# Layer norm statistics: six one-column operations moved from VectorE to GpSimd in a three-stage kernel on eight cores

## The chip, the cores and the metric

One Trainium2 chip, all 8 of its cores. Each core runs the same program on its own half of one of the four batches; no core waits for another. The metric is device time in microseconds (us) of the slowest core, from one launch.

Engines: PE is TensorE (matmuls), DVE is VectorE, ACT is ScalarE, POOL is GpSimd, SP issues DMAs only. ACT also issues DMAs. Each engine runs its instructions strictly in the order in which the program lists them; a waiting instruction holds everything behind it on its engine.

## The reference

For x of shape (4, 8192, 1024) in f32, four residual blocks:

```python
def _layernorm(x, axis=-1, eps=1e-5):
    m = jnp.mean(x, axis=axis, keepdims=True)
    v = jnp.var(x, axis=axis, keepdims=True)
    return (x - m) / jnp.sqrt(v + eps)
...
    x = x + _L0_attn_a_ref(_layernorm(x, axis=-1), ...)
    x = x + _L0_ffn_ref(_layernorm(x, axis=-1), ...)
    x = x + _L0_attn_b_ref(_layernorm(x, axis=-1), ...)
    x = x + _L0_ffn_ref(_layernorm(x, axis=-1), ...)
```

The first block is a linear recurrence written with a cumulative sum along the sequence (softplus, exp, projections by 1024x1024 weights). The second and the fourth multiply by a 1024x1024 weight plus a low-rank part and add a bias. The third is single-head attention over the whole sequence of 8192 with q, k and v of width 1024. Ahead of each stands a layer norm without gain or bias, and those four layer norms are what the change touches.

## The kernel before

A core holds 64 tiles of 128 rows by 1024 columns. Three stages follow each other, with a barrier of all engines between them.

**Stage 1** (`p1A`, `p1B`, 64 tiles, about 190 to 1590 us of the profile). `p1A(i)` loads a tile of x, normalises it with `ln`, transposes it on PE (L187) and copies it out of PSUM (L409). `p1B(i)` makes three products of 16 matmuls each (L420, L434, L461); DVE adds a bias (L427), ACT makes the softplus (L440, L442), POOL makes two products (L450, L454), PE sums them over the rows. The loop writes `p1B(i)`, then `p1A(i + 3)`. The statistics of tile i + 3 wait for POOL's L454 of tile i, since both use the same buffer of xn_bf; on PE the transposes of tile i + 3 stand ahead of the products of tile i + 1.

**Stage 2** (`p2A`, `p2B`, `p2C`, 64 tiles, about 1700 to 4085 us). `p2A(i)` finishes the first block: POOL makes L640 and L657 from the loaded delta, PE does the cumulative sum (L646, L651), ACT an exponential (L660), DVE L662, POOL L666 and L669, DVE L671, POOL L675, whose result is x1. `p2B(i)` normalises x1 with `ln`, transposes it, has ACT copy it (L690), runs 16 matmuls (L697), DVE adds the bias (L704), POOL the residual (L707), giving x2. `p2C(i)` normalises x2 with `ln` and stores it, and for the first 32 tiles stores x2 as well. The loop's order is:

```python
            for i in range(NT):
                p2C(i)
                if i + 3 < NT:
                    p2loads(i + 3)
                    p2A(i + 3)
                if i + 1 < NT:
                    p2B(i + 1)
```

So POOL's queue holds, tile after tile, L707 | L640, L657, L666, L669, L675 | L707, and the two layer norms of a trip lie at the two bars, on DVE and ACT.

**Stage 3** (about 4085 us to the end). The queries of the core's 32 own tiles are made first. Four rounds follow; each makes keys and values of 16 tiles and runs all 32 query tiles against them (`qS`: scores L898, row maximum L906, exponential L933; `qB`: transposes L965; `qC`: product with v L989, carried sum L1003). In the last round alone, `qC` goes on for each of the 32 tiles with the division (L1015, L1018), `ln`, transposes, the copy L1031, 16 matmuls L1038, L1045 on DVE and the last addition L1050 on POOL.

**The layer norm** (`ln`, L191 to L216) is called once per tile in stage 1, twice in stage 2 and once per query tile in the last round: 64 + 128 + 32 = 224 times. DVE sums the row (L192), ACT sums the squares (L194), and then a string of operations on single columns, 128x1, of a small tile of statistics: L197 minus mean, L199 mean square, L201 square of the mean, L203 variance, L205 plus epsilon, L207 reciprocal, all on DVE; L209 square root on ACT; L211 on DVE; and L213 on ACT, which writes the normalised tile.

The order of the work is written by hand. `Sched.add` puts an instruction at the end of its engine's list, with its waits ahead of it. On DVE, ACT and POOL each instruction also waits for the semaphore of the one before it on its own engine, so no two of an engine overlap. The memory of the kernel and its DMAs are not touched by the change.

Of the kernel before, what the change touches and what calls it, by code (L numbers as in the profile page):

```python
# [76 lines left out]
def build(phases=3, dbg=False, cut=None):  # L77
# [46 lines left out]
    sch = Sched()  # L124
# [36 lines left out]
    s_cst = C(nc.sbuf_tensor("s_cst", [128, 4], F32))  # L161
# [29 lines left out]
    def ln(xin, xn_bf, stats, w_x):  # L191
        mv = sch.add("vector", lambda e: e.reduce_sum(stats[:, 0:1], xin[:, :], AX), w_x,  # L192
                     inc=("v", 1))
        msq = sch.add("scalar", lambda e: e.activation(s_sqscr[:, :], xin[:, :], AF.Square,  # L194
                                                       accum_out=stats[:, 1:2]), w_x,
                      inc=("s", 1))
        sch.add("vector", lambda e: e.tensor_mul(stats[:, 2:3], stats[:, 0:1], s_cst[:, 0:1]),  # L197
                (VM(mv),), inc=("v", 1))
        sch.add("vector", lambda e: e.tensor_mul(stats[:, 3:4], stats[:, 1:2], s_cst[:, 1:2]),  # L199
                (SM(msq),), inc=("v", 1))  # L200
        sch.add("vector", lambda e: e.tensor_mul(stats[:, 4:5], stats[:, 2:3], stats[:, 2:3]),  # L201
                inc=("v", 1))
        sch.add("vector", lambda e: e.tensor_sub(stats[:, 5:6], stats[:, 3:4], stats[:, 4:5]),  # L203
                inc=("v", 1))
        sch.add("vector", lambda e: e.tensor_add(stats[:, 6:7], stats[:, 5:6], s_cst[:, 2:3]),  # L205
                inc=("v", 1))
        mv3 = sch.add("vector", lambda e: e.reciprocal(stats[:, 7:8], stats[:, 6:7]),  # L207
                      inc=("v", 1))
        ms3 = sch.add("scalar", lambda e: e.activation(stats[:, 8:9], stats[:, 7:8], AF.Sqrt),  # L209
                      (VM(mv3),), inc=("s", 1))  # L210
        mv4 = sch.add("vector", lambda e: e.tensor_mul(stats[:, 9:10], stats[:, 2:3],  # L211
                                                       stats[:, 8:9]), (SM(ms3),), inc=("v", 1))
        mxn = sch.add("scalar", lambda e: e.activation(xn_bf[:, :], xin[:, :], AF.Identity,  # L213
                                                       bias=stats[:, 9:10], scale=stats[:, 8:9]),
                      (VM(mv4),), inc=("s", 1))
        return mxn  # L216

    wtmp_prev = {0: None, 1: None}
# [39 lines left out]
    try:  # L258
# [34 lines left out]
        for n in range(2):  # L293
# [3 lines left out]
                inc=("t", 1) if n == 1 else None)  # L297
# [3 lines left out]
        for n in range(2):  # L301
# [3 lines left out]
                inc=("t", 1) if n == 1 else None)  # L305
# [4 lines left out]
        for mch in range(8):  # L310
# [4 lines left out]
            for n in range(2):  # L315
# [5 lines left out]
                    inc=("t", 1) if n == 1 else None)  # L321
# [7 lines left out]
        for mch in range(8):  # L329
            mml = None  # L330
            for n in range(2):
                for k in range(8):
# [7 lines left out]
                        inc=("t", 1) if (n == 1 and k == 7) else None)  # L340
# [40 lines left out]
        if phases >= 1:  # L381
# [118 lines left out]
            for i in range(NT):  # L500
                p1B(i)
                if i + 3 < NT:
# [21 lines left out]
                          inc=("v", 1))  # L524
# [3 lines left out]
            for n in range(2):  # L528
# [5 lines left out]
                          inc=("v", 1))  # L534
# [9 lines left out]
            for n in range(2):  # L544
# [27 lines left out]
            for n in range(2):  # L572
# [5 lines left out]
                            inc=("v", 1))  # L578
            mub_ = None
            for n in range(2):  # L580
# [5 lines left out]
                            inc=("v", 1))  # L586
# [164 lines left out]
        if phases >= 3:  # L751
# [36 lines left out]
            for g in range(8):  # L788
                pg = g % 2
                mev = prep_group(range(4 * g, 4 * g + 4), pg)  # L790
                for c in range(8):
                    half = c % 2
                    mq = None
                    for k in range(8):
# [6 lines left out]
                            inc=("t", 1) if k == 7 else None)  # L801
# [33 lines left out]
            for r in range(KR):  # L835
                sch.barrier()
                for gg in range(4):
                    pg = (8 + r * 4 + gg) % 2
                    mev = prep_group(range(16 * r + 4 * gg, 16 * r + 4 * gg + 4), pg)
                    for c in range(8):  # L840
                        half = c % 2
                        mq = None
                        for k in range(8):
# [6 lines left out]
                                inc=("t", 1) if k == 7 else None)  # L850
# [6 lines left out]
                    for t in range(4):  # L857
                        mv = None
                        for n in range(2):
                            for k in range(8):  # L860
# [7 lines left out]
                                    inc=("t", 1) if (n == 1 and k == 7) else None)  # L868
# [325 lines left out]
```

How the kernel before makes its waits and increments, by code:

```python
        def f(eng):  # L1094
            for item in sch.prog[name]:
                if item[0] == "w":
                    eng.wait_ge(sems[item[1]], item[2])
                else:
                    _, fn, inc = item
                    ins = fn(eng)
                    if inc is not None:
                        ins.then_inc(sems[inc[0]], inc[1])
```

## Time and profile before

| what | value |
| --- | --- |
| two timed runs | 7904.24 and 8106.61 us |
| their median | 8005.43 us |
| the profiled execution | 7995.44 us |
| its span, slowest core (core 5) | 7993.0 us |
| spans of the eight cores | 7902.8 to 7993.0 us |
| busy PE / DVE / ACT / POOL | 57% / 25% / 29% / 17% of the span |

The span runs from the first to the last instruction of a core; 2.4 us of the execution lie outside it. The busy shares are means over three stages that have different limits: POOL is busy for 41.91 of 110 us in stage 2 (2000 to 2110 us) and hardly at all in stage 3. PE's granted clock moves between 1.2 and 2.4 GHz, and a matmul's length with it. All rows below are of core 5.

### The profile page before, as it was taken

To read this page: it belongs to the slowest core of one execution; us is meant where nothing else is said; L and a number is where in the kernel's file an instruction comes from. 1 tells how busy PE (TensorE), PEld (TensorE's weight loads), DVE (VectorE), ACT (ScalarE), POOL (GpSimd) and SP (SyncE) were. 2 spreads that over 40 slices of the span, in tenths; PEclk is the share of its full clock that TensorE was granted. 3 is DMA by queue.
4 is the path that set the end of the run, shared out by engine and by line. 5 is a ranking of instruction groups with operands and counts; after the bars stand their busy time and mean duration, and the time that the engine had idled before them with its cause. 6 is when DMAs were issued, how large, how long until landed. Compare 5 with 4: busy or idle time off the path is not lost.

```text
span 7993.0 us, 64715 instructions; the slowest of 8 cores (7902.8 to 7993.0 us)
## 1 busy us (share of the span) xinstructions
PE 4578.3 (57%) x20288; PEld 2000.9 (25%) x20288; DVE 2020.4 (25%) x3640; ACT 2319.2 (29%) x3522; POOL 1324.0 (17%) x614
## 2 busy tenths in 40 slices
PE   3666666612222222222257899799799975555555
PEld 1222222200000000000023444344344432222222
DVE  1222222213333333333310222133132212222222
ACT  0333333302222222222233343234233212222222
POOL 1222222233333333333310000000000000000000
PEclk8888888855555555555578999999998777777677
DMA  4111111131111111111112011122122101111110
GB/s 125 71 71 71 71 71 72 66 116 59 63 67 59 63 65 46 48 54 48 46 49 59 32 53 53 33 93 86 35 80 74 67 31 44 40 44 40 44 40 29
DMA packets 183205, 475.76 MB, mean 60 GB/s; under 512 B 51149, under 2 KB 51278, under 8 KB 182868
## 3 DMA queue, kind: packets, MB, share of 16 engines
q1 hardware_dynamic: 98740, 295.19, 11.5%
q10 hardware_dynamic: 84128, 176.45, 5.7%
q8 instruction: 167, 2.74, 0.1%
q14 instruction: 170, 1.39, 0.1%
HBM read 295.12 MB, written 176.42 MB: 59 GB/s over the span
## 4 chain that ended last, share of the span: by engine, by line
PE 47%; ACT 16%; DVE 16%; POOL 10%; issue 5%; DMA 3%; ACTq 1%; DVEq 1%; POOLq 0%; SPq 0%
PE PC L989 13%; PE PA L898 6%; PE PB L898 6%; PE PB L697 5%; PE PA L420 4%; DVE st L192 3%; PE PA L844 3%; PE PB L861 3%; ACT L209 2%; PE PT L187 2%; PE PC L1038 2%; DVE st L199 2%; DVE st L197 2%; POOL p2F L666 2%; POOL p2D L669 2%
## 5 line engine op out<-in xcount | busy, mean ns | idle before, releaser
L989 PE MATMUL PC<-v_res,pt_sb 128*128 128x512 bf16 x4096 | 1027.9, 415 | 284.6 <-ACT pt_sb L976 278.8
L187 PE MATMUL PT<-s_id,xn2b 128*128 128x128 bf16 x512 | 64.7, 306 | 1273.2 <-ACT xn2b L213 1273.2
L1050 POOL TENSOR_TENSOR s_out<-zs,x3b 128x1024 f32<-128x1024 f32 x32 | 75.0, 2343 | 3833.5 <-DVE zs L1045 3833.5
L989 PEld LDWEIGHTS PC<-v_res,pt_sb 128*128 128x128 bf16 x4096 | 424.1, 105 | 835.1 <-issue 525.1
L898 PE MATMUL PA<-kT_res,qT_t 128*128 128x512 bf16 x2048 | 499.3, 400 | 42.7 <-ACT P_bf L933 22.4
L898 PE MATMUL PB<-kT_res,qT_t 128*128 128x512 bf16 x2048 | 483.4, 391 | 0.0
L697 PE MATMUL PB<-W_eff,xn2T 128*128 128x512 bf16 x1024 | 386.6, 561 | 88.4 <-ACT xn2T L690 88.4
L209 ACT ACT_TABLE_LOAD x154 | 197.6, 1283 | 742.8 <-DVE st L207 742.8
L187 PEld LDWEIGHTS PT<-s_id,xn2b 128*128 128x128 bf16 x512 | 49.5, 137 | 1328.6 <-issue 1328.6
L450 POOL TENSOR_TENSOR g_bf<-delta_f,s_B1bc 128x1024 bf16<-128x1024 f32 x64 | 150.3, 2348 | 1151.9 <-ACT delta_f L442 1151.9
L420 PE MATMUL PA<-W_dd,xnT 128*128 128x512 bf16 x1024 | 330.8, 494 | 0.0
L707 POOL TENSOR_TENSOR p2H<-p2G,p2F 128x1024 f32<-128x1024 f32 x64 | 149.6, 2337 | 950.7 <-DVE p2G L704 950.7
L869 DVE TENSOR_TENSOR v_res<-PB,s_bvbc 128x1024 bf16<-128x1024 f32 x64 | 78.4, 1225 | 854.2 <-PE PB L861 854.2
L898 PEld LDWEIGHTS PA<-kT_res,qT_t 128*128 128x128 bf16 x2048 | 208.2, 102 | 313.5 <-issue 131.8
L861 PE MATMUL PB<-WvT,xg3T 128*128 128x512 bf16 x1024 | 243.3, 393 | 71.0 <-DVE v_res L869 71.0
L844 PE MATMUL PA<-xg3T,WkT 128*128 128x512 bf16 x1024 | 264.2, 427 | 24.8 <-ACT xg3T L781 24.8
L898 PEld LDWEIGHTS PB<-kT_res,qT_t 128*128 128x128 bf16 x2048 | 205.1, 100 | 257.1 <-issue 66.4
L194 ACT ACTIVATE s_sqscr<-p2H 128x1024 bf16<-128x1024 f32 x64 | 67.6, 1057 | 659.3 <-POOL p2H L707 659.3
L187 PE MATMUL PT<-s_id,xn_bf 128*128 128x128 bf16 x512 | 64.7, 306 | 336.5 <-ACT xn_bf L213 336.5
L1003 DVE SCALAR_TENSOR_TENSOR zs<-zl,pstat,PC 128x1024 f32<-128x1024 f32 x96 | 122.9, 1280 | 525.4 <-PE PC L989 525.4
L906 DVE TENSOR_REDUCE cmax<-PB 128x1 f32<-128x512 f32 x256 | 177.1, 692 | 284.9 <-PE PB L898 284.9
L704 DVE TENSOR_TENSOR p2G<-PB,s_bfbc 128x1024 f32<-128x1024 f32 x64 | 78.4, 1224 | 641.4 <-PE PB L697 641.4
(167 smaller groups left out, 7104.8 us busy)
## 6 DMA issues: line engine op xcount, KB each, us to landing
sc_z<-zs ACTq DMA_DIRECT2D x96, 512.0 KB, 5.0
zl<-sc_z SPq DMA_DIRECT2D x96, 512.0 KB, 4.9
xb<-x SPq DMA_DIRECT2D x64, 512.0 KB, 3.9
sc_delta<-delta_f ACTq DMA_DIRECT2D x64, 512.0 KB, 2.6
sc_res<-res_f ACTq DMA_DIRECT2D x64, 512.0 KB, 2.6
p2A<-x SPq DMA_DIRECT2D x64, 512.0 KB, 4.1
p2B<-sc_delta SPq DMA_DIRECT2D x64, 512.0 KB, 4.5
p2C<-sc_res SPq DMA_DIRECT2D x64, 512.0 KB, 5.3
```

What stands on the lines that cost most here:

```text
L187: e.transpose(o, i_, s_id[:, :]),
L192: mv = sch.add("vector", lambda e: e.reduce_sum(stats[:, 0:1], xin[:, :], AX), w_x, inc=("v", 1))
L197: sch.add("vector", lambda e: e.tensor_mul(stats[:, 2:3], stats[:, 0:1], s_cst[:, 0:1]), (VM(mv),), inc=("v", 1))
L199: sch.add("vector", lambda e: e.tensor_mul(stats[:, 3:4], stats[:, 1:2], s_cst[:, 1:2]), (SM(msq),), inc=("v", 1))
L209: ms3 = sch.add("scalar", lambda e: e.activation(stats[:, 8:9], stats[:, 7:8], AF.Sqrt), (VM(mv3),), inc=("s", 1))
L420: mdp = sch.add("tensor", lambda e, nn=n, kk=k, qq=q3: e.matmul(PA[:, nn * 512:(nn + 1) * 512], xnT[qq][:, kk, :], W_dd[:, kk * 1024 + nn ...
L697: mf1 = sch.add("tensor", lambda e, nn=n, kk=k, pp=p: e.matmul(PB[:, nn * 512:(nn + 1) * 512], xn2T[pp][:, kk, :], W_eff[:, kk * 1024 + nn ...
L844: mq = sch.add("tensor", lambda e, cc=c, kk=k, hh=half, pp=pg: e.matmul(PA[:, hh * 512:(hh + 1) * 512], WkT[:, kk * 1024 + cc * 128: kk * ...
L861: mv = sch.add("tensor", lambda e, nn=n, kk=k, tt=t, pp=pg: e.matmul(PB[:, nn * 512:(nn + 1) * 512], xg3T[pp][:, kk, tt * 128:(tt + 1) * 128],
L898: e.matmul(o[:, of:of + 512], qT_t[pp][:, cc, :], kT_res[:, cc, nn * 512:(nn + 1) * 512], start=(cc == 0), stop=(cc == 7)),
L906: mrx = sch.add("vector", lambda e, nn=n, o=ps_, of=off: e.reduce_max(cmax[:, nn:nn + 1], o[:, of:of + 512], AX), (TM(msmm),), inc=("v", 1))
L989: mpv = sch.add("tensor", lambda e, jj=j, nn=n, pp=p: e.matmul(PC[:, nn * 512:(nn + 1) * 512], pt_sb[pp][:, jj, :], v_res[:, jj * 1024 + n ...
```

## The change

Six of the nine small operations of `ln` go from DVE to POOL: L197, L199, L201, L203, L205 and L211. They keep their operands, their types and their places in the program. The reciprocal L207 stays on DVE and now waits for POOL's L205; L213 on ACT now waits for POOL's L211. The row sum, the squares and the square root are as they were. Nothing else in the program differs.

```diff
-        sch.add("vector", lambda e: e.tensor_mul(stats[:, 2:3], stats[:, 0:1], s_cst[:, 0:1]),
-                (VM(mv),), inc=("v", 1))
-        sch.add("vector", lambda e: e.tensor_mul(stats[:, 3:4], stats[:, 1:2], s_cst[:, 1:2]),
-                (SM(msq),), inc=("v", 1))
...
+        sch.add("gpsimd", lambda e: e.tensor_mul(stats[:, 2:3], stats[:, 0:1], s_cst[:, 0:1]),
+                (VM(mv),), inc=("g", 1))
+        sch.add("gpsimd", lambda e: e.tensor_mul(stats[:, 3:4], stats[:, 1:2], s_cst[:, 1:2]),
+                (SM(msq),), inc=("g", 1))
+        sch.add("gpsimd", lambda e: e.tensor_mul(stats[:, 4:5], stats[:, 2:3], stats[:, 2:3]),
+                inc=("g", 1))
+        sch.add("gpsimd", lambda e: e.tensor_sub(stats[:, 5:6], stats[:, 3:4], stats[:, 4:5]),
+                inc=("g", 1))
+        mg6 = sch.add("gpsimd", lambda e: e.tensor_add(stats[:, 6:7], stats[:, 5:6],
+                                                       s_cst[:, 2:3]), inc=("g", 1))
         mv3 = sch.add("vector", lambda e: e.reciprocal(stats[:, 7:8], stats[:, 6:7]),
-                      inc=("v", 1))
+                      (GM(mg6),), inc=("v", 1))
         ms3 = sch.add("scalar", lambda e: e.activation(stats[:, 8:9], stats[:, 7:8], AF.Sqrt),
                       (VM(mv3),), inc=("s", 1))
-        mv4 = sch.add("vector", lambda e: e.tensor_mul(stats[:, 9:10], stats[:, 2:3],
-                                                       stats[:, 8:9]), (SM(ms3),), inc=("v", 1))
+        mg9 = sch.add("gpsimd", lambda e: e.tensor_mul(stats[:, 9:10], stats[:, 2:3],
+                                                       stats[:, 8:9]), (SM(ms3),), inc=("g", 1))
         mxn = sch.add("scalar", lambda e: e.activation(xn_bf[:, :], xin[:, :], AF.Identity,
                                                        bias=stats[:, 9:10], scale=stats[:, 8:9]),
-                      (VM(mv4),), inc=("s", 1))
+                      (GM(mg9),), inc=("s", 1))
```

In the following lists a letter after "waits" is a semaphore: v is DVE's own, s ACT's, g POOL's, t PE's, lA, lB and sx2 are DMAs. Names are the program's tiles with their buffer numbers.

POOL in stage 2, kernel before, one trip of the loop and what follows it:

```order
L707 TENSOR_TENSOR p2H1<-p2G2,p2F2 128x1024 [waits g,v,sx21]
L640 TENSOR_TENSOR p2g00<-p2B0,s_B1bc 128x1024 [waits g,lB0,t]
L657 TENSOR_TENSOR p2D0<-p2B0,s_A1bc 128x1024 [waits g]
L666 TENSOR_TENSOR p2F2<-p2E0,s_R2bc 128x1024 [waits g,s]
L669 TENSOR_TENSOR p2D0<-p2G2,p2F2 128x1024 [waits g,v]
```

POOL at the same place, kernel after (st3_1 holds the statistics of x2):

```order
L707 TENSOR_TENSOR p2H1<-p2G1,p2F1 128x1024 [waits g,v,sx21]
L197 TENSOR_TENSOR st3_1<-st3_1,s_cst 128x1 [waits g,v]
L199 TENSOR_TENSOR st3_1<-st3_1,s_cst 128x1 [waits g,s]
L201 TENSOR_TENSOR st3_1<-st3_1 128x1 [waits g]
L203 TENSOR_TENSOR st3_1<-st3_1 128x1 [waits g]
L205 TENSOR_TENSOR st3_1<-st3_1,s_cst 128x1 [waits g]
L211 TENSOR_TENSOR st3_1<-st3_1 128x1 [waits g,s]
L640 TENSOR_TENSOR p2g00<-p2B0,s_B1bc 128x1024 [waits g,lB0,t]
L657 TENSOR_TENSOR p2D0<-p2B0,s_A1bc 128x1024 [waits g]
L666 TENSOR_TENSOR p2F1<-p2E0,s_R2bc 128x1024 [waits g,s]
```

L640 and L657, which stood right behind L707, now stand behind six small operations, the last of which waits for ACT's square root. The second layer norm of the trip (st2) comes in the same way between L675 and the next L707.

POOL in stage 1, kernel after (st_0 is one of three buffers of statistics):

```order
L450 TENSOR_TENSOR g_bf<-delta_f,s_B1bc 128x1024 [waits g,s,t]
L454 TENSOR_TENSOR m_bf<-xn_bf,cs_bf 128x1024 [waits g,s]
L197 TENSOR_TENSOR st_0<-st_0,s_cst 128x1 [waits g,v]
L199 TENSOR_TENSOR st_0<-st_0,s_cst 128x1 [waits g,s]
L201 TENSOR_TENSOR st_0<-st_0 128x1 [waits g]
L203 TENSOR_TENSOR st_0<-st_0 128x1 [waits g]
L205 TENSOR_TENSOR st_0<-st_0,s_cst 128x1 [waits g]
L211 TENSOR_TENSOR st_0<-st_0 128x1 [waits g,s]
```

Before, L450 and L454 followed each other with nothing between them.

## Rows read from the trace of the kernel before

**Rows 1.** The page's chain that ended last, by engine.

```profile
PE 47%; ACT 16%; DVE 16%; POOL 10%; issue 5%; DMA 3%; ACTq 1%; DVEq 1%; POOLq 0%; SPq 0%
```

**Rows 2.** Timeline, stage 1: start us, us, engine, line, op, tiles, count [idle before].

```profile
919.35 2.11 POOL L454 TENSOR_TENSOR m_bf<-xn_bf,cs_bf 128x1024 bf16<-128x1024 bf16 x1 [0.20 <-POOL g_bf L450]
921.56 1.22 DVE L192 TENSOR_REDUCE st<-xb 128x1 f32<-128x1024 f32 x1 [1.64 <-POOL m_bf L454]
924.27 0.16 DVE L207 RECIPROCAL st<-st 128x1 f32<-128x1 f32 x1
926.11 0.16 DVE L211 TENSOR_TENSOR st<-st 128x1 f32<-128x1 f32 x1 [1.68 <-ACT st L209]
926.37 1.24 ACT L213 ACTIVATE xn_bf<-xb,st 128x1024 bf16<-128x1024 f32 x1 [0.36 <-DVE st L211]
927.75 1.01 PE L187 MATMUL PT<-s_id,xn_bf 128*128 128x128 bf16 x8 [5.13 <-ACT xn_bf L213]
```

**Rows 3.** Timeline of PE, stage 1: two tiles' first product after the pause.

```profile
351.71 5.80 PE L420 MATMUL PA<-W_dd,xnT 128*128 128x512 bf16 x16
374.46 4.67 PE L420 MATMUL PA<-W_dd,xnT 128*128 128x512 bf16 x16
```

**Rows 4.** Timeline, stage 2, first half: from L707 to L666.

```profile
2515.80 2.34 POOL L707 TENSOR_TENSOR p2H<-p2G,p2F 128x1024 f32<-128x1024 f32 x1 [14.84 <-DVE p2G L704]
2518.40 2.35 POOL L640 TENSOR_TENSOR p2g<-p2B,s_B1bc 128x1024 bf16<-128x1024 f32 x1 [0.27 <-POOL p2H L707]
2520.89 2.34 POOL L657 TENSOR_TENSOR p2D<-p2B,s_A1bc 128x1024 f32<-128x1024 f32 x1
2520.93 2.31 DVE L199 TENSOR_TENSOR st<-st,s_cst 128x1 f32<-128x1 f32 x1 [0.17 <-DVE st L197]
2524.95 1.24 ACT L213 ACTIVATE xn3b<-p2H,st 128x1024 bf16<-128x1024 f32 x1 [0.36 <-DVE st L211]
2527.16 1.28 ACT L660 ACT_TABLE_LOAD   x1 [0.97 <-ACT xn3b L213]
2528.46 1.06 ACT L660 ACTIVATE p2E<-p2D 128x1024 f32<-128x1024 f32 x1
2529.66 2.35 POOL L666 TENSOR_TENSOR p2F<-p2E,s_R2bc 128x1024 f32<-128x1024 f32 x1 [6.43 <-ACT p2E L660]
```

**Rows 5.** Timeline, stage 2, second half: L666, then the layer norm of x1.

```profile
3532.64 2.34 POOL L666 TENSOR_TENSOR p2F<-p2E,s_R2bc 128x1024 f32<-128x1024 f32 x1 [5.95 <-ACT p2E L660]
3537.70 1.28 DVE L671 SCALAR_TENSOR_TENSOR p2E<-p2C,s_Dbc,p2D 128x1024 f32<-128x1024 f32 x1 [7.97 <-POOL p2D L669]
3539.13 2.34 POOL L675 TENSOR_TENSOR p2F<-p2E,p2A 128x1024 f32<-128x1024 f32 x1 [1.60 <-DVE p2E L671]
3541.66 0.16 DVE L199 TENSOR_TENSOR st<-st,s_cst 128x1 f32<-128x1 f32 x1 [0.17 <-DVE st L197]
3542.71 0.16 DVE L207 RECIPROCAL st<-st 128x1 f32<-128x1 f32 x1
```

**Rows 6.** Timeline, stage 2: one tile of the first half, two of the second.

```profile
2508.05 6.21 PE L697 MATMUL PB<-W_eff,xn2T 128*128 128x512 bf16 x16 [1.36 <-ACT xn2T L690]
...
3548.56 6.48 PE L697 MATMUL PB<-W_eff,xn2T 128*128 128x512 bf16 x16 [1.36 <-ACT xn2T L690]
3585.82 4.94 PE L697 MATMUL PB<-W_eff,xn2T 128*128 128x512 bf16 x16 [1.36 <-ACT xn2T L690]
```

**Rows 7.** Timeline, stage 3, last round: the last product of three tiles.

```profile
6746.59 4.92 PE L1038 MATMUL PC<-W_eff,pt_sb 128*128 128x512 bf16 x16 [1.36 <-ACT pt_sb L1031]
...
7011.04 5.81 PE L1038 MATMUL PC<-W_eff,pt_sb 128*128 128x512 bf16 x16 [1.36 <-ACT pt_sb L1031]
...
7055.38 5.83 PE L1038 MATMUL PC<-W_eff,pt_sb 128*128 128x512 bf16 x16 [1.36 <-ACT pt_sb L1031]
```

**Rows 8.** Timeline of POOL at the program's start: two small operations.

```profile
20.89 0.19 POOL L269 CAST s_ldT<-s_wtmp 128x4 bf16<-128x4 f32 x1 [20.19 <-DMA s_wtmp<-ldT]
...
34.44 0.10 POOL L285 MEMSET s_cst<- 128x1 f32 x1
```

More of the change, by code:

```diff
@@ L196, in ln @@
                       inc=("s", 1))
-        sch.add("vector", lambda e: e.tensor_mul(stats[:, 2:3], stats[:, 0:1], s_cst[:, 0:1]),
-                (VM(mv),), inc=("v", 1))
-        sch.add("vector", lambda e: e.tensor_mul(stats[:, 3:4], stats[:, 1:2], s_cst[:, 1:2]),
-                (SM(msq),), inc=("v", 1))
-        sch.add("vector", lambda e: e.tensor_mul(stats[:, 4:5], stats[:, 2:3], stats[:, 2:3]),
-                inc=("v", 1))
[L203 to L206, printed above, removed]
+        sch.add("gpsimd", lambda e: e.tensor_mul(stats[:, 2:3], stats[:, 0:1], s_cst[:, 0:1]),
[8 more added lines that the diff above has]
+                                                       s_cst[:, 2:3]), inc=("g", 1))
         mv3 = sch.add("vector", lambda e: e.reciprocal(stats[:, 7:8], stats[:, 6:7]),
-                      inc=("v", 1))
+                      (GM(mg6),), inc=("v", 1))
         ms3 = sch.add("scalar", lambda e: e.activation(stats[:, 8:9], stats[:, 7:8], AF.Sqrt),
                       (VM(mv3),), inc=("s", 1))
-        mv4 = sch.add("vector", lambda e: e.tensor_mul(stats[:, 9:10], stats[:, 2:3],
-                                                       stats[:, 8:9]), (SM(ms3),), inc=("v", 1))
+        mg9 = sch.add("gpsimd", lambda e: e.tensor_mul(stats[:, 9:10], stats[:, 2:3],
+                                                       stats[:, 8:9]), (SM(ms3),), inc=("g", 1))
         mxn = sch.add("scalar", lambda e: e.activation(xn_bf[:, :], xin[:, :], AF.Identity,
                                                        bias=stats[:, 9:10], scale=stats[:, 8:9]),
-                      (VM(mv4),), inc=("s", 1))
+                      (GM(mg9),), inc=("s", 1))
         return mxn
```

## The prediction

> **What bounds the kernel now.** I read the chain that ended last first. PE holds 47% of it, and ACT, DVE and POOL together 42% [rows 1]: no engine is full, and a good part of the time is work handed from one to the next. So the question is where the strings of `ln` lie, and the timeline of one tile of each stage answers it. Rounds 0 to 2 of stage 3 hold no `ln` and are left out.
>
> In stage 1 PE stands idle 5.13 us in every tile until L213 has written the normalised tile [rows 2]. That tile's statistics start when POOL's L454 ends (921.46, L192 at 921.56). So the period of a tile runs through the whole string: each tenth of a microsecond in it is paid 64 times.
>
> In stage 2 the period of a tile is one closed chain: L707, the norm of x2 and L660's exponential, L666, L669, L671, the norm of x1, transposes, L697, L704, L707. The norm of x1 lies on it. The norm of x2 does too at present, since ACT comes to L660's table load only after L213 and its DMA issues: the load starts 0.97 us after L213 ended, while L657, whose result it needs, ended at 2523.23, 3.9 us before [rows 4]. In the last round of stage 3 PE waits for the norm of x3 likewise, 32 times.
>
> **The change, part by part.**
>
> *Price of a small POOL operation.* The trace has no two-input operation of one column on POOL. The nearest row is a cast of 128x4: 0.19 us; a memset of 128x1 takes 0.10 [rows 8]. Lower bound 0.10, since every operation must at least write; the difference of the two, 0.09, is what reading one input costs. A second input read after the first would give 0.28, and scaling the cast by how much longer a big two-input operation is than a big one-input one would lie above that; I take 0.45 as the far end, an estimate, more than twice the cast. I take 0.19, by the nearest row. DVE needs 0.16 [rows 2]. The gap from one POOL operation to the next is 0.14 (L640 ends 2520.75, L657 starts 2520.89) [rows 4], and 0.20 where a second engine is waited for too (L454) [rows 2]. A handover to POOL takes 0.14 to 0.15 (L660 to L666, L671 to L675) [rows 4, 5], one from POOL to DVE 0.10 (L454 to L192) [rows 2]; I use 0.13.
>
> *The string where POOL is idle (stages 1 and 3).* Now L192 ends at 922.78 and the reciprocal at 924.43: 1.65 us [rows 2]. Then: 0.15 handover, five operations 0.95, gaps 0.20 and three of 0.14 (0.62), 0.13 back to DVE, 0.16 for the reciprocal: 2.01, so +0.36. Around L211 ACT idles 0.36 now [rows 2]; then 0.14 + 0.19 + 0.12 = 0.45, so +0.09. Together +0.45 per norm: stage 1 64 x 0.45 = 29, last round 32 x 0.45 = 14.
>
> *The norm of x2 in stage 2.* Here two things change. DVE's L197 and L199 stall at present: L199 takes 2.31 us and ends with POOL's L657 [rows 4]. That stall goes, and L213 starts some 2.7 us earlier. But L640 and L657 now stand behind the norm on POOL. Counting from the end of L707 (2518.14): L192 ends at about 1.4, the reciprocal at 1.4 + 2.01 = 3.4, the square root at 3.7, L211 at 4.0. L640 starts at 4.2 and ends at 6.55, L657 at 9.0, the table load of L660 at 9.13. Now it starts at 2527.16 - 2518.14 = 9.02. So a stall of 2 to 3 us is removed and the wait that takes its place is as long: +0.11. In the second half ACT has one DMA issue less in front (x2 is stored for the first 32 tiles only) and POOL's idle time ahead of L666 is 5.95 instead of 6.43 [rows 4, 5]. That 0.48 is lost then, since POOL's queue decides: +0.59. What is queued behind L640 is PE's L646 and DVE's L662, some 4 us later; L669, which needs them, starts more than 5 us after L646 and L651 would be done, so they stay hidden.
>
> *The norm of x1.* L675 ends at 3541.47, which is 2.49 after L671 (3538.98), and the reciprocal now ends 3.89 after it [rows 5]. Then: L675 to 2.49, 0.14, 0.95, 0.62, 0.13, 0.16 = 4.49, +0.60, with L211 +0.69.
>
> *Stage 2 in sum:* 61 full trips: 32 x (0.11 + 0.69) = 26, 29 x (0.59 + 0.69) = 37, together 63.
>
> The chain alone thus gives 29 + 63 + 14 = +106 us.
>
> *PE's clock.* The same 16 matmuls L697 take 6.48 us in one tile and 4.94 in the next [rows 6], L420 5.80 and 4.67 [rows 3], L1038 4.92 to 5.83 [rows 7]. After its pause PE starts at 1.2 GHz and goes to 2.4 GHz somewhere in these products, and where it does so decides their length. I take it that the rise does not move with a tile that comes late; a late start then has less slow work ahead and half the delay is given back, in tile after tile, until the product is as short as it gets. In the last round two tiles start 44.34 apart with 5.81 and 5.83 [rows 7], with 0.9 to give until 4.92: I count 0 instead of 14. First half of stage 2: L697 takes 6.21 [rows 6], with 1.27 down to 4.94 and 0.80 needed: I count 6 of the 26. Second half: one of the two tiles shown is already short, and 1.28 is more than they can give: I count 25 of the 37. Stage 1: every other tile is short already. It has little to give; if the short ones became like the long ones, that would be +0.57 per tile, 36 us. I add 15 to the 29. Sum: 44 + 6 + 25 + 0 = +75.
>
> The profiled execution took 7995 us, so the forecast is 8070 us, +0.9%. The median before is 10 us above the profiled execution, but its two runs lie 202 us apart.
>
> *A rule weighed.* POOL's rows show 0.09 us between an operation that reads nothing and one that reads one input [rows 8]. The Trainium skill (GPSIMD Engine Reference, section 7, Performance pitfalls for Q7 kernels) says that each read command costs about 102 cycles that don't overlap with the previous one, which speaks against this change; the rows agree for one read, and none here shows two. Its section 3.1 gives 4497 ns for a two-input addition of 2048 columns, which would make the fixed part small. The rival below works the two-read case out from rows.
>
> **The rivals.**
>
> *A, the second read is not hidden, slower.* 0.28 instead of 0.19 per operation. Six operations lie on the path in stages 1 and 3 and twelve in stage 2: 64 x 6 + 61 x 12 + 32 x 6 = 1308, times 0.09 = 118. With the chain's 106 that is 224; the clock has no room left to give it back in stage 2, perhaps 20 in the last round: +205, 8200 us. For it: the step from memset to cast. Against it: two inputs can be asked for together. It passes 2% from about 0.25 us per operation.
>
> *B, the delay is taken up everywhere.* Stage 1 also gives back by new long and short tiles: +25 in all, 8020 us. For it: L420's length moves by 1.13 us without anything else changing [rows 3]. Against it: half of the tiles are at the short end.
>
> *C, faster.* The stall is what counts. L199 held until L657 ends shows POOL and DVE excluding each other [rows 4]. The Trainium skill (SBUF — State Buffer, section SBUF: two separate sides) has the same rule, an exclusive port pair, for two-input DVE operations. If L660 still followed L213, 2.7 us less per norm of x2 would give 61 x 2.7 = 165, less 29, 14 and 61 x 0.69 = 42 elsewhere: -80, 7915 us. Against it: L657 stands behind the string in POOL's order, and L660 needs it.
>
> *D, a POOL operation takes 0.45 us or more.* 1308 x 0.26 = 340 more than the chain: 8440 us. Nothing in the rows asks for it.
>
> **How the numbers follow.** Forecast 0.50 (8040 to 8120), A 0.28, B 0.12, C 0.05, D 0.05. A measurement of this kernel tells about 2% from no change, 160 us. Faster: C, 0.05. Slower by over 2%: D and nearly all of A, 0.32. Within: 0.63. The range 7975 to 8225 holds forecast, A and B.
>
> **What would show it.** Right: the six operations on POOL at 0.19 to 0.20 with gaps of 0.14; in stage 2 the table load of L660 released by POOL's L657 instead of following L213, about 9.1 us after L707's end; L666's idle time alike in both halves; PE's wait for xn_bf at 5.5 to 5.6 us instead of 5.13; L697 and L1038 shorter on average, L420 longer. Wrong: small operations at 0.25 or more (A), L660 still after L213 (C), a mean L420 at or below the present one (B).

## The result, and the profile after

The kernel after takes 8172.15 us (median of 34 runs, 7962.63 to 8426.31), the kernel before 8047.48 (33 runs, 7904.24 to 8363.13). Both medians hold runs in which one die of the chip ran at a lower clock; the ratio of the undisturbed runs is 1.0063 [1.0043, 1.0082], which on 8000 us is +50 us (34 to 66). That lies within 2% and within the range; the forecast was +75.

The profiled execution took 7995.33 us, the same as before's 7995.44, and this is a trap. I measured the stages of every core from the first to the last L450 (stage 1), from the first to the last L707 (stage 2), from there to the first L213 of the last round, and from the first to the last L213 of the last round:

| us, over the cores | before | after |
| --- | --- | --- |
| stage 1 | 1382.4 to 1403.2, mean 1391.7 | 1418.6 to 1448.3, mean 1428.5 |
| stage 2 | 2312.6 to 2314.3 | 2335.0 to 2337.8 |
| to the last round | 2430.8 to 2437.6; cores 4 and 5: 2524.7, 2528.1 | 2432.9 to 2436.5 |
| last round | 1363.8 on four cores, 1368.8 to 1378.1 on the others | 1363.1 to 1363.8 on all |

So before's profile shows core 5 with some 90 us too much in rounds without any `ln`; its granted clock there was 0.91 (4100 to 6520 us), on the cores without the excess 0.94 or 0.95. Stage by stage the change costs 37 (between the means), 22 and 0 (the last round on the cores that took 1363.8 before), 59 us. Stage 1 needs a second look, since its length follows the granted clock core by core: before, cores 4 and 5 had 0.84 (200 to 1580 us) and took 1382 to 1383 us, the others 0.78 to 0.83 and took up to 1403; after, cores 4 to 7 had 0.82 and took 1419 us, cores 0 and 1 had 0.74 and took 1448. Compared at their best, stage 1 goes from 1383 to 1419: +36, and the sum is 58. (Rows of after are of core 1 where nothing else is said.)

The page's chain that ended last, by engine, of the kernel after:

```profile
PE 49%; POOL 17%; ACT 14%; DVE 9%; issue 6%; DMA 3%; ACTq 1%; POOLq 1%; DVEq 0%; SPq 0%
```

Against [rows 1] POOL has 17% for 10% and DVE 9% for 16%: the chain moved with the six operations, and also with L640 and L657, as the next rows show. In stage 1, timeline of after, beside [rows 2]:

```profile
913.87 1.22 DVE L192 TENSOR_REDUCE st<-xb 128x1 f32<-128x1024 f32 x1 [1.65 <-POOL m_bf L454]
915.24 0.19 POOL L197 TENSOR_TENSOR st<-st,s_cst 128x1 f32<-128x1 f32 x1 [1.47 <-DVE st L192]
915.63 0.19 POOL L199 TENSOR_TENSOR st<-st,s_cst 128x1 f32<-128x1 f32 x1 [0.20 <-POOL st L197]
915.96 0.19 POOL L201 TENSOR_TENSOR st<-st 128x1 f32<-128x1 f32 x1
916.30 0.19 POOL L203 TENSOR_TENSOR st<-st 128x1 f32<-128x1 f32 x1
916.63 0.19 POOL L205 TENSOR_TENSOR st<-st,s_cst 128x1 f32<-128x1 f32 x1
916.92 0.16 DVE L207 RECIPROCAL st<-st 128x1 f32<-128x1 f32 x1 [1.83 <-POOL st L205]
918.80 0.19 POOL L211 TENSOR_TENSOR st<-st 128x1 f32<-128x1 f32 x1 [1.98 <-ACT st L209]
919.09 1.24 ACT L213 ACTIVATE xn_bf<-xb,st 128x1024 bf16<-128x1024 f32 x1 [0.43 <-POOL st L211]
920.47 1.01 PE L187 MATMUL PT<-s_id,xn_bf 128*128 128x128 bf16 x8 [5.54 <-ACT xn_bf L213]
```

All six take 0.19 us, with gaps of 0.14, and 0.20 where ACT's sum is waited for too. From L192's end (915.09) to the reciprocal's (917.08) it is 1.99 us; 2.01 was worked out. PE waits 5.54 us, for 5.13.

In stage 2, timeline of after beside [rows 4, 5]:

```profile
2517.26 2.34 POOL L707 TENSOR_TENSOR p2H<-p2G,p2F 128x1024 f32<-128x1024 f32 x1 [10.72 <-DVE p2G L704]
2523.42 0.19 POOL L211 TENSOR_TENSOR st<-st 128x1 f32<-128x1 f32 x1 [0.70 <-ACT st L209]
2523.70 1.24 ACT L213 ACTIVATE xn3b<-p2H,st 128x1024 bf16<-128x1024 f32 x1 [0.43 <-POOL st L211]
2523.87 2.34 POOL L640 TENSOR_TENSOR p2g<-p2B,s_B1bc 128x1024 bf16<-128x1024 f32 x1 [0.27 <-POOL st L211]
2526.36 2.34 POOL L657 TENSOR_TENSOR p2D<-p2B,s_A1bc 128x1024 f32<-128x1024 f32 x1
2528.77 1.28 ACT L660 ACT_TABLE_LOAD   x1 [3.83 <-POOL p2D L657]
2531.27 2.34 POOL L666 TENSOR_TENSOR p2F<-p2E,s_R2bc 128x1024 f32<-128x1024 f32 x1 [2.57 <-ACT p2E L660]
2536.32 1.29 DVE L671 SCALAR_TENSOR_TENSOR p2E<-p2C,s_Dbc,p2D 128x1024 f32<-128x1024 f32 x1 [6.66 <-POOL p2D L669]
2542.04 0.16 DVE L207 RECIPROCAL st<-st 128x1 f32<-128x1 f32 x1 [3.11 <-POOL st L205]
```

The stall of VectorE is gone, and L213 follows L707's end (2519.60) by 4.10 us; before it was 6.81 (2518.14 to 2524.95). It buys nothing. L640 starts 0.27 after L211, and the table load of L660, which before followed L213 and its DMA issues, now waits 3.83 us and is released by POOL's L657. It starts 9.17 us after L707's end (worked out: 9.13; before: 9.02). The norm of x1, from L671's end (2537.61) to the reciprocal's (2542.20), takes 4.59; 4.49 was worked out and 3.89 it was.

### The profile page after: what moved, and what is told of

Read it like the earlier page. It is cut to its first block, busy times and chain, and to the rows that moved or that the text cites. A ratio compares the mean times of both kernels' runs of the same rounds, so it can differ in the third digit from the quotient of the medians.

```text
span 7993.8 us, 65195 instructions; the slowest of 8 cores (7951.8 to 7993.8 us)
## 1 busy us (share of the span) xinstructions
PE 4531.1 (57%) x20288; PEld 1991.3 (25%) x20288; DVE 1559.3 (20%) x2296; ACT 2319.3 (29%) x3522; POOL 1579.1 (20%) x1958
## 4 chain that ended last, share of the span: by engine, by line
PE 49%; POOL 17%; ACT 14%; DVE 9%; issue 6%; DMA 3%; ACTq 1%; POOLq 1%; DVEq 0%; SPq 0%
PE PC L989 12%; PE PA L898 6%; PE PB L898 6%; PE PA L420 4%; PE PB L697 4%; PE PA L844 3%; PE PB L861 3%; ACT L209 2%; DVE st L192 2%; PE PT L187 2%; PE PC L1038 2%; POOL p2F L675 2%; POOL p2F L666 2%; POOL p2g L640 2%; POOL p2D L657 2%
## 5 line engine op out<-in xcount | busy, mean ns | idle before, releaser
L989 PE MATMUL PC<-v_res,pt_sb 128*128 128x512 bf16 x4096 | 992.4, 405 | 284.7 <-ACT pt_sb L976 279.5
L197 POOL TENSOR_TENSOR st<-st,s_cst 128x1 f32<-128x1 f32 x224 | 42.4, 189 | 3518.1 <-DVE st L192 3505.2
L187 PE MATMUL PT<-s_id,xn2b 128*128 128x128 bf16 x512 | 64.7, 306 | 1095.4 <-ACT xn2b L213 1095.4
L989 PEld LDWEIGHTS PC<-v_res,pt_sb 128*128 128x128 bf16 x4096 | 416.4, 103 | 809.8 <-issue 407.1
L898 PE MATMUL PB<-kT_res,qT_t 128*128 128x512 bf16 x2048 | 462.9, 379 | 0.0
L697 PE MATMUL PB<-W_eff,xn2T 128*128 128x512 bf16 x1024 | 341.5, 508 | 88.4 <-ACT xn2T L690 88.4
L420 PE MATMUL PA<-W_dd,xnT 128*128 128x512 bf16 x1024 | 365.5, 534 | 0.0
L187 PEld LDWEIGHTS PT<-s_id,xn2b 128*128 128x128 bf16 x512 | 49.5, 138 | 1150.7 <-issue 1150.7
L450 POOL TENSOR_TENSOR g_bf<-delta_f,s_B1bc 128x1024 bf16<-128x1024 f32 x64 | 150.3, 2349 | 839.7 <-ACT delta_f L442 839.7
L707 POOL TENSOR_TENSOR p2H<-p2G,p2F 128x1024 f32<-128x1024 f32 x64 | 149.6, 2337 | 685.7 <-DVE p2G L704 685.7
L187 PE MATMUL PT<-s_id,xn_bf 128*128 128x128 bf16 x512 | 64.7, 306 | 360.4 <-ACT xn_bf L213 360.4
L646 PE MATMUL PA<-p2g,s_tri 128*128 128x512 bf16 x64 | 32.4, 610 | 410.4 <-POOL p2g L640 410.4
L461 PE MATMUL PA<-WrT,xnT 128*128 128x512 bf16 x1024 | 262.4, 416 | 0.0
L434 PE MATMUL PB<-WcT,xnT 128*128 128x512 bf16 x1024 | 258.5, 411 | 0.0
```

The lines of the kernel that those rows point to most:

```text
L187: e.transpose(o, i_, s_id[:, :]),
L420: mdp = sch.add("tensor", lambda e, nn=n, kk=k, qq=q3: e.matmul(PA[:, nn * 512:(nn + 1) * 512], xnT[qq][:, kk, :], W_dd[:, kk * 1024 + nn ...
L434: mcs = sch.add("tensor", lambda e, nn=n, kk=k, qq=q3: e.matmul(PB[:, nn * 512:(nn + 1) * 512], xnT[qq][:, kk, :], WcT[:, kk * 1024 + nn * ...
L461: mrs = sch.add("tensor", lambda e, nn=n, kk=k, qq=q3: e.matmul(PA[:, nn * 512:(nn + 1) * 512], xnT[qq][:, kk, :], WrT[:, kk * 1024 + nn * ...
L697: mf1 = sch.add("tensor", lambda e, nn=n, kk=k, pp=p: e.matmul(PB[:, nn * 512:(nn + 1) * 512], xn2T[pp][:, kk, :], W_eff[:, kk * 1024 + nn ...
L898: e.matmul(o[:, of:of + 512], qT_t[pp][:, cc, :], kT_res[:, cc, nn * 512:(nn + 1) * 512], start=(cc == 0), stop=(cc == 7)),
```

## The experiments

"Theory G" in the quoted texts is the prediction's account with the sizes that the first comparison of the traces gave: each string longer, no further price of any operation, and a part given back by PE's clock. So its figures for the single stages were taken from the traces of the two kernels and not worked out ahead of them; "Rival L" is the chain alone.

### One stage at a time

Three kernels are the kernel before with a second function `ln_pool`, the changed `ln`, called in one stage only: stage 1, stage 2 (both norms), the last round.

```diff
-                mxn = ln(xb[p], xn_bf[q3], st1[q3], tuple(w_x))
+                mxn = ln_pool(xb[p], xn_bf[q3], st1[q3], tuple(w_x))
```

> Only the 64 norms of stage 1 have their six operations on POOL. Theory G (the longer string is real in every stage, PE's clock rise takes it up in stage 2 and the last round and cannot in stage 1): stage 1, from the first L450 to the last, goes from 1383 to 1403 us to 1419 to 1448, that is 36 to 50 more, as in the changed kernel; stage 2 stays at 2314, the last round at 1364; ratio about 1.005. Rival L (the string adds straight, 0.45 us per norm, and nothing is given back anywhere): 29 more in stage 1, ratio 1.0035.

> Only the 128 norms of stage 2 have their six operations on POOL. Theory G: stage 2, from the first L707 to the last, goes from 2314 to 2336 us, with every trip near 37.55 us and L697 shorter than the 561 ns mean of before; stage 1 and the last round as before; ratio about 1.003. Rival L: 63 more, 2377 us, L697 unchanged, ratio 1.008.

> Only the 32 norms of the last round have their six operations on POOL. Theory G: the last round, from the first L213 to the last, stays at 1364 us (44.37 per tile) although PE's wait for the norm is 0.4 us longer; L1038 and L989 are shorter instead; ratio 1.000. Rival L: 14 more, 1378 us, ratio 1.002.

Measured, with the change in stage 1 alone: stage 1 1418 to 1419 us on the four cores with a granted clock of 0.82 there (up to 1449 on those with 0.79 and 0.74), stage 2 2313 to 2314, last round 1363.8; ratio 1.0021 [0.9845, 1.0198]. In stage 2 alone: 2336.6 to 2338.0, with the other stages as before; ratio 1.0031 [0.9903, 1.0159]. In the last round alone: 1363.5 to 1365.5 on six cores (1427 to 1429 on cores 4 and 5, with a granted clock of 0.67 for 0.73 there); no ratio. In this last profile stage 1, which is unchanged, took 1382 to 1384 us on cores 4 and 5 (granted clock 0.84) and 1416 to 1427 on the other six (0.71 to 0.73): a lower clock alone makes stage 1 as long as the change does, and only cores with a like clock may be compared. So compared, the times of the stages, +36, +24 and 0, add up to the whole change within 2 us. The ratios are too wide to say more; the stages within one execution are what tells the parts apart.

### The norm of x2 alone

In the kernel before, only the call that normalises x2 (`p2C`) is `ln_pool`.

```diff
-                mxn3 = ln(H_[p], xn3b[p], st3[p], (GM(mk2[("x2", i)]),
+                mxn3 = ln_pool(H_[p], xn3b[p], st3[p], (GM(mk2[("x2", i)]),
```

> Only the norm of x2 in stage 2 (64 of the 128 there) has its six operations on POOL; the norm of x1 stays on DVE. It removes the two DVE stalls and puts the string ahead of L640 and L657. Theory G: L213 of x2 starts 2.7 us sooner after L707 than before, L660's table load does not; a trip of the first half stays at 37.55 us, one of the second half goes from a mean near 36.8 to 37.55, stage 2 2330 to 2338 us against 2314. Rival C (the stall is what counts): 2314 - 165 = 2150 us.

Measured, in one run: stage 2 2333.4 to 2334.8 us, for 2312.6 to 2314.3. The stall of DVE is gone here, and yet the stage is 20 us slower and not 165 faster. Rival C is refuted: the wait for L657 takes the stall's place (L660's table load is released by it here too). The chain gives 32 x 0.11 + 29 x 0.59 = 21 for this norm alone, which agrees with its being paid in full, and the mean of L697 hardly moves (555 ns for 561). When the norm of x1 is moved too, the stage pays 2 us more, where the chain gives 61 x 0.69 = 42, and the mean of L697 falls to 507. So what is given back is the delay of x1's norm, which stands right ahead of L697. (The norm of x1 alone was not run.)

### A longer string on the old engine

If only the length of the string counts, VectorE must show the same. L205 is issued k more times (with the same result), in the norm of x1 and in the last round; k = 4 makes the string 1.05 us longer, k = 8 2.1 us.

```diff
+        for _ in range(4):
+            sch.add("vector", lambda e: e.tensor_add(stats[:, 6:7], stats[:, 5:6],
+                                                     s_cst[:, 2:3]), inc=("v", 1))
```

> The kernel before with L205 repeated four more times on DVE in the norm of x1 and in the last round's norm: 1.05 us more in each of these strings, at known prices and without POOL. Theory G: stage 2 goes from 2314 to 2336 us and no further, the last round stays at 1364 us, and L697 and L1038 are shorter in return (means of 561 and 542 ns before, under 500 and 520). Rival L (a string's length adds straight): stage 2 2314 + 64 = 2378 us, last round 1364 + 33 = 1397 us.

> The same with eight repeats, 2.1 us more in each string. Theory G: this is more than the product behind it can give back (L697 6.2 to 4.9 us), so stage 2 leaves its 37.55 us per trip and takes 2410 to 2430 us, and the last round goes to about 46.1 per tile, 1417 us, twice the dose of the run with four repeats but far more than twice its cost. Rival L: 2314 + 128 = 2442 and 1364 + 65 = 1429 us, twice the cost of four repeats.

Measured:

| per norm | stage 2 | last round | mean of L1038, ns |
| --- | --- | --- | --- |
| 0 (before) | 2312.6 to 2314.3 | 1363.8 | 542 |
| +1.05 us (k = 4) | 2336.6 to 2341.5 | 1364.5 on five cores | 492 to 499 on these five |
| +2.1 us (k = 8) | 2423.6 to 2426.4 | 1418.3 to 1418.5 | 558 to 561 |

64 and 32 times 1.05 us are 67 and 34; paid were 24 and 1. Twice the dose, 134 and 67, cost 111 and 55: the second 1.05 us was paid with more than itself. The totals are as Theory G expected, but its reason, that the product behind the pause has nothing left to give, is not what the rows show. In the last round (core 6, means of 20 tiles) PE's wait for L213 is 1.02 us longer with k = 4, and L1038 gives back 0.67 and L989 0.33. With k = 8 the wait is 2.18 us longer, L989 gives back 0.71, and L1038, instead of being at its shortest, is 0.26 longer than before. Why the lengths change over in this way stays open. One expectation missed: L697's mean was to fall under 500 ns and was 504 to 515. The rows of L1038 with k = 8, timeline of PE, last round:

```profile
7002.97 6.45 PE L1068 MATMUL PC<-W_eff,pt_sb 128*128 128x512 bf16 x16 [1.35 <-ACT pt_sb L1061]
...
7049.10 5.58 PE L1068 MATMUL PC<-W_eff,pt_sb 128*128 128x512 bf16 x16 [1.36 <-ACT pt_sb L1061]
```

They start 46.13 us apart and no longer 44.37, and take turns at two lengths (L1068 is L1038 in this file).

### The clock held up

To take the clock out of the sum, matmuls of which nobody reads the result are put into PE's pauses of stage 1 and of the last round, once in the kernel before (20 per tile in stage 1, 34 and 36 in the last round) and once in the kernel after (21, 36 and 36, since its pauses are longer). The added work is s_id times 512 columns of a weight, into a PSUM tile that is free there. Stage 2 has no fill.

```diff
+    def filler(n, dst, src, waits):
+        for f in range(n):
+            sch.add("tensor", lambda e, d_=dst, s_=src: e.matmul(
+                d_[:, 0:512], s_id[:, :], s_[:, 0:512], start=True, stop=True),
+                waits if f == 0 else ())
...
+                if i > 2:
+                    filler(20, PB, W_dd, (SM(mk[("csbf", i - 3)]),))
```

> The kernel before with extra matmuls, whose results nobody reads, in PE's pauses: 20 of 512 columns ahead of each tile's transposes in stage 1, 34 and 36 ahead of the transposes and of L989 in the last round. They fill most of each pause, so that PE's clock stays at 2.4 GHz. Stage 2 is as before. Theory G: L420 falls from a mean of 494 to 516 ns to 379 to 400, stage 1 from 1383 to 1403 us to about 1290, the last round from 1364 to about 1210 to 1230 us; the whole near 7680. Rival: the granted clock does not rise for it, stage 1 and the last round stay or get longer because the extra matmuls delay the real ones.

> The changed kernel with the same extra matmuls (21, 36 and 36). With the clock held, nothing is left that could take up the longer string. Theory G: stage 1 is 26 to 29 us longer than in c1_before_fill and the last round 13 to 14 us longer, 0.41 to 0.45 per norm, while without the extra matmuls the two kernels' last rounds were equal at 1363.8 us. Rival (something other than the clock hides the string in the last round): the last rounds of the two are equal here too.

Measured, in the profiled run of each: the kernel before with the fill 7632.44 us, the kernel after with it 7677.79. The granted clock is 0.93 and 0.96 in stage 1 and 0.98 to 0.99 in the last round (6500 to 7150 us), for 0.84 and 0.73 without the fill. Stage 1 takes 1275.8 to 1280.2 and 1290.8 to 1292.8; L420 has a mean of 382 and 381 ns in them. So the string costs +15 (mean of the cores) where 26 to 29 were expected, and in the last round +10 (1193.5 to 1196.2, against 1204.8 to 1205.6) where 13 to 14 were. Timeline of PE, kernel before with the fill (L193 the added matmuls, L187 the transposes, L428 is L420):

```profile
910.52 5.05 PE L193 MATMUL PB<-W_dd,s_id 128*128 128x512 bf16 x20
915.40 0.61 PE L187 MATMUL PT<-s_id,xn_bf 128*128 128x128 bf16 x8
915.85 3.62 PE L428 MATMUL PA<-W_dd,xnT 128*128 128x512 bf16 x16
```

And the kernel after with the fill:

```profile
919.46 4.70 PE L193 MATMUL PB<-W_dd,s_id 128*128 128x512 bf16 x21
925.15 0.61 PE L187 MATMUL PT<-s_id,xn_bf 128*128 128x128 bf16 x8 [1.00 <-ACT xn_bf L219]
925.60 3.62 PE L428 MATMUL PA<-W_dd,xnT 128*128 128x512 bf16 x16
```

In the first the transposes did not wait: the fill itself was late, 0.53 us after L219 (L213 here) had ended at 914.87. Over 29 or 30 tiles of each core from 500 to 1100 us, the way from the start of L192 to the end of L213 took 6.08 us in the one and 6.48 in the other, +0.40; from there to the transposes 0.36 and 0.25. So 0.11 of the 0.40 is paid by the fill of the first kernel already, and 0.29 is left; the period of a tile grows by just that, from 20.48 to 20.77 us. The comparison shows that with the clock nearly level the tile's period grows by the string and by nothing more; the shortfall against 26 to 29 comes from my fill. In the last round the way from L213 to the transposes is 0.18 and 0.14 us, and most tiles of the one start 38.62 us apart and of the other 38.97: +0.35, the string less these 0.04. Without the fill this difference was 0.

### The other way out of the stall

VectorE's L199, which reads two tiles' columns, ended with POOL's L657 [rows 4]. In this kernel the string stays on VectorE, but as three `tensor_scalar` operations with numbers or one-column pointers as the second operand (their values are the reference's, with the sign of the variance turned and turned back by the square root's scale of -1). L211 keeps its two inputs at first, and is changed too in the second kernel.

```diff
+        sch.add("vector", lambda e: e.tensor_scalar(stats[:, 2:3], stats[:, 0:1], -1.0 / 1024.0,
+                                                    None, ALU.mult), (VM(mv),), inc=("v", 1))
+        sch.add("vector", lambda e: e.tensor_scalar(stats[:, 3:4], stats[:, 1:2], 1.0 / 1024.0,
+                                                    EPS, ALU.mult, ALU.add),
...
+        sch.add("vector", lambda e: e.tensor_scalar(stats[:, 6:7], stats[:, 2:3], stats[:, 2:3],
+                                                    stats[:, 3:4], ALU.mult, ALU.subtract),
```

> All of ln stays on DVE, but its five operations ahead of the reciprocal become three that read one tensor and take their other operands as immediates or as pointer scalars; the sign of the variance is turned and the square root takes scale -1. Theory P (DVE's L197 and L199 stall in stage 2 because they read two tensors from SBUF while POOL runs): the stalls are gone, each takes 0.16 us, L213 of x2 starts 3.6 us sooner after L707, stage 2 shrinks by 200 to 260 us, and with the shorter string elsewhere the whole takes 7650 to 7720, ratio 0.965 to 0.975. Rival Q (POOL holds up every small DVE operation): the stalls stay at 1 to 2 us, only the two missing operations count, 0.5 us per norm, ratio 0.985 to 0.995.

> As e8_oneinput, and L211's product too is written as a one-tensor operation with a pointer scalar; in e8_oneinput it was the only small two-input operation left, and took 2.08 us in the norm of x2. Theory P: it takes 0.16 us, L660's table load comes 1.9 us sooner, stage 2 goes from 2113 to 1995 to 2020 us, the whole 7570 to 7610, ratio 0.955 to 0.965. Rival: L657 or the exponential takes over as the bound and stage 2 stays within 30 us of 2113.

Measured: with L211 left as it was, 7696.63 us in the profiled run, stage 2 2112.5 to 2113.8, last round 1333 to 1337 on most cores. With L211 changed as well, 7612.23 us in the profiled run and 7597.18 in the quickest, stage 2 2001 to 2007. Timeline of the first of the two, stage 2, core 3 (lines one lower than in the kernel before):

```profile
2411.25 2.34 POOL L639 TENSOR_TENSOR p2g<-p2B,s_B1bc 128x1024 bf16<-128x1024 f32 x1 [0.27 <-POOL p2H L706]
2412.48 0.15 DVE L197 TENSOR_SCALAR st<-st 128x1 f32<-128x1 f32 x1
2412.81 0.15 DVE L199 TENSOR_SCALAR st<-st 128x1 f32<-128x1 f32 x1 [0.17 <-DVE st L197]
2413.07 0.27 DVE L202 TENSOR_SCALAR st<-st 128x1 f32<-128x1 f32 x1
2413.44 0.16 DVE L205 RECIPROCAL st<-st 128x1 f32<-128x1 f32 x1
2413.73 2.34 POOL L656 TENSOR_TENSOR p2D<-p2B,s_A1bc 128x1024 f32<-128x1024 f32 x1
2414.01 2.08 DVE L210 TENSOR_TENSOR st<-st 128x1 f32<-128x1 f32 x1 [0.40 <-ACT st L207]
```

L197 to L202 run at 0.15 to 0.27 us in the middle of POOL's L639; L210, one column wide but with two inputs, starts 0.28 after L656 does, takes 2.08 and ends 0.02 us after it. With that one also changed, some 105 to 112 us more go from stage 2, 306 to 313 in all. Not all of it is the stall: the string is also shorter, three instructions for five. Where nothing stalls, from the start of L192 to the end of L213, it takes 5.65 us and with L211 changed 5.71, for 6.08 before. What such a shortening is worth differs as much as what a delay costs: the first kernel's 0.43 us took 31 us from the last round, where 32 x 0.43 = 14, and 17 from stage 1 (1365 to 1366 us on the best cores), where 64 x 0.43 = 28; the second kernel's 0.37 took 31 and 4. But rival C was right that the stall has a price; it was wrong that this change collects it.

### Both together

One-input operations, and the fill in all three stages (18 matmuls per tile in stage 1, 27 in stage 2, 31 and 36 in the last round).

> e9_oneinput6 with extra matmuls in PE's pauses of stage 1 (18), stage 2 (27, from the end of L666 on) and the last round (31 and 36). Theory G: L420, L697, L989 and L1038 near full speed in all of them; stage 1 about 1270 us, stage 2 about 150 us below e9_oneinput6, last round about 1200; the whole 7150 to 7300, ratio 0.905 to 0.925. Rival: the chip grants less clock for the extra work in rounds 0 to 2 or elsewhere, and 100 us or more of the gain is lost.

Measured: 7266.76 us (median of 5), ratio 0.9141 [0.9091, 0.919] to the kernel before. Stage 1 takes 1276 us, stage 2 1946 to 1950, the last round 1200 to 1204. Two expectations missed: stage 2 was to be about 150 us below the kernel without the fill and is 57 below (2004 on average), and L1038 was to come near full speed and has a mean of 426 to 434 ns, for 387 in the kernel before with the fill. From its page, the granted clock in tenths of full speed, over 40 equal slices of the span:

```profile
PEclk9899999966676766776788999999999999999999
```

Only stage 2 (the sixes and sevens) is left at the low clock in part, with a mean of 0.70 (1700 to 3500 us, core 3): there the fill starts only when L666's counterpart ends, after a pause of 5.62 us, and L697's counterpart still takes 5.30:

```profile
2439.47 8.23 PE L193 MATMUL PB<-W_eff,s_id 128*128 128x512 bf16 x26
2448.85 0.61 PE L187 MATMUL PT<-s_id,xn2b 128*128 128x128 bf16 x8 [1.15 <-ACT xn2b L218]
2450.99 5.30 PE L707 MATMUL PB<-W_eff,xn2T 128*128 128x512 bf16 x16 [1.53 <-ACT xn2T L700]
...
2470.80 8.12 PE L193 MATMUL PB<-W_eff,s_id 128*128 128x512 bf16 x27 [5.62 <-POOL p2F L673]
```

## Why the prediction was right

It was right in its class, in its range and, in the main, in its mechanism; what the clock gives back in each stage was an estimate that came out near, with two errors that lie the same way. The terms of the sum came out so:

| term of the prediction | worked out, us | measured, us |
| --- | --- | --- |
| small POOL operation | 0.19 | 0.19 (mean of 224: 189 ns) |
| string per norm, POOL idle | +0.45 | +0.40 |
| L660 after L707's end | 9.13 | 9.17 |
| stage 1 | +44 | +36 between cores of like clock (+37 by the means) |
| stage 2, first and second half | +6, +25 | +22 together |
| last round | 0 | 0 |
| sum | +75 | +58 by stages, +50 (34 to 66) by the ratio |

**The small operation and rival A.** 1308 operations lie on the path, so 0.09 us more each would have been +118. They take 0.19, as long as a cast of four columns that reads one input [rows 8]: a second input costs nothing that can be seen. Rival A and rival D fall by this row. The Trainium skill (GPSIMD Engine Reference, section 7, Performance pitfalls for Q7 kernels) has some 102 cycles for each read command that does not overlap with the one before; the trace, with 189 to 193 ns for every one of the six lines, shows nothing of such a price for the second input.

**Stage 2, norm of x2.** "A stall of 2 to 3 us is removed and the wait that takes its place is as long" is what the rows show: the start of L660 moved from 9.02 to 9.17 us, with another releaser, and POOL's idle time ahead of L666, 6.46 us in the first half and 5.95 in the second before, is 2.57 in both now. The kernel with this norm alone confirmed it.

**What the clock gives back.** "I take it that the rise does not move with a tile that comes late" was a choice without a row. The signs it named came: the mean of L697 fell from 561 to 507 ns and that of L1038 from 542 to 524, that of L420 rose. In the last round it can now be read off one tile. PE's rows of before, core 0:

```profile
6914.52 9.95 PE L989 MATMUL PC<-v_res,pt_sb 128*128 128x512 bf16 x32 [8.91 <-ACT pt_sb L976]
6934.01 1.01 PE L187 MATMUL PT<-s_id,xn4b 128*128 128x128 bf16 x8 [9.54 <-ACT xn4b L213]
6936.38 5.81 PE L1038 MATMUL PC<-W_eff,pt_sb 128*128 128x512 bf16 x16 [1.36 <-ACT pt_sb L1031]
...
6980.73 5.83 PE L1038 MATMUL PC<-W_eff,pt_sb 128*128 128x512 bf16 x16 [1.36 <-ACT pt_sb L1031]
```

And of after, core 3:

```profile
6924.99 9.86 PE L989 MATMUL PC<-v_res,pt_sb 128*128 128x512 bf16 x32 [8.85 <-ACT pt_sb L976]
6944.74 1.01 PE L187 MATMUL PT<-s_id,xn4b 128*128 128x128 bf16 x8 [9.89 <-ACT xn4b L213]
6947.11 5.60 PE L1038 MATMUL PC<-W_eff,pt_sb 128*128 128x512 bf16 x16 [1.36 <-ACT pt_sb L1031]
6991.51 5.58 PE L1038 MATMUL PC<-W_eff,pt_sb 128*128 128x512 bf16 x16 [1.36 <-ACT pt_sb L1031]
```

PE waits 0.35 us longer for L213 (9.54, now 9.89); L1038 is 0.2 us shorter and L989 0.1, and the tiles start 44.35 and 44.40 apart: the period has not moved. On average over 20 tiles (core 6 of each) PE waits 0.39 us longer; L1038 gives back 0.25 of it, L989 0.12, and the pause ahead of L989 0.02. So more than half of the delay comes back in the product right behind it, as the prediction had it, and nearly all of the rest in the next product behind a pause, which it had not; this is why the last round costs 0. In stage 2, L707 came every 36.8 us in the second half before and comes every 37.54 now: 29 x 0.74 = 21, where the prediction had 25. In the first half it was 37.54 already and is 37.55 now: next to nothing is paid, where I charged 6. The same 37.5 us stand with the norm of x2 alone moved and with k = 4.

**Stage 1.** The prediction let the short products become long ones. Timeline of PE, before, core 5:

```profile
418.83 4.68 PE L420 MATMUL PA<-W_dd,xnT 128*128 128x512 bf16 x16
440.45 5.80 PE L420 MATMUL PA<-W_dd,xnT 128*128 128x512 bf16 x16
463.19 4.68 PE L420 MATMUL PA<-W_dd,xnT 128*128 128x512 bf16 x16
```

And after, core 5:

```profile
452.92 4.61 PE L420 MATMUL PA<-W_dd,xnT 128*128 128x512 bf16 x16
474.89 5.56 PE L420 MATMUL PA<-W_dd,xnT 128*128 128x512 bf16 x16
498.16 5.87 PE L420 MATMUL PA<-W_dd,xnT 128*128 128x512 bf16 x16
521.39 6.20 PE L420 MATMUL PA<-W_dd,xnT 128*128 128x512 bf16 x16
544.95 4.67 PE L420 MATMUL PA<-W_dd,xnT 128*128 128x512 bf16 x16
```

Before, short and long take turns, two tiles in 44.36 us, 22.18 each. After, one in three or four is short, and this window has four tiles in 92.03, 23.01 each; over 55 tiles core 5 has 22.22 us before and 22.84 now. The mean of L420 went from 494 to 516 up to 508 to 536 ns. The longest stretches of long products belong to the cores with the lower granted clock: after, core 0 with 0.74 has one short product in five or six, and before, core 6 with 0.78 one in three or four. So 16 us on core 6 and 52 on core 0, which one finds by comparing each core with itself, are no prices of the change. That the loss at like clock, 36 us, is above the string's 0.40 x 64 = 26 is the clock's doing, since with the clock held no more than the string was paid. Why the lengths go over from a cycle of two tiles to one of three stays open.

**Where it was off.** Two terms were too high by 8 and 9 us, stage 1 (+44) and stage 2 (+31). In stage 1, 3 us are the string (0.40 for 0.45) and 5 the clock, for which 15 were added as a guess and some 10 were paid. In stage 2 the chain held, and the clock gave back 41 of its 63 us where I counted on 32. Rival B (+25, the delay taken up everywhere) is as near to the +50 of the ratio as the forecast is, but its reason does not hold: in stage 1 the delay is not taken up, and the sum by stages, +58, is nearer to the forecast.

## What to carry to other kernels

A stall that an instruction shows is worth what stands behind it in the chain: before moving it to another engine, write down what that engine's queue holds behind the new place, and when that would be done. Where PE pauses in every tile, a matmul's length depends on when it starts, so that a few tenths of a microsecond cost anything between nothing and more than themselves; sum the chain first, then look in the rows for how the lengths of the products move. And compare stages core by core, with the granted clock of each beside them, before believing two equal totals: here the profiled executions agree within 0.1 us, and some 58 us of cost were hidden by 90 us on two cores whose clock was lower in another stage.

## What the runs showed of the hardware that I had not expected

- **Two inputs are held, one is not.** A 128x1 operation of VectorE with two tiles as inputs waits for a running POOL operation (2.31 us for L199 [rows 4], 2.08 for L210), while one with a number or a pointer to a column runs beside it (0.15 to 0.27, the same as where POOL is idle). The Trainium skill (SBUF — State Buffer, section SBUF: two separate sides) has this for two-input operations; the trace agrees, and the pointer counts as no second input here. Writing six instructions as four of the other form took 306 to 313 us from stage 2, the shorter string included.
- **Work nobody reads can be worth its time.** 20 matmuls in PE's pause of each tile took 106 us or more from stage 1, and 34 and 36 took 168 from the last round, as the granted clock rises from 0.84 to 0.93 of 2.4 GHz and from 0.73 to 0.99: L420 needs 382 ns for 494 to 516, L1038 387 for 542.
- **A period that does not move.** The last round takes 1363.8 us with strings longer by 0, 0.40 and 1.05 us (the last: 1364.5), and then 1418.5 at 2.1; with a string 0.37 or 0.43 shorter it takes 1333.
